# Who splits the expert weights and activations: GpSimd's share moves to VectorE and ScalarE in a routed feed-forward stage

## What was changed

ScalarE now writes the high part of three of the four pairs itself, by running the same two activations a second time from PSUM into `hid_part[0]`. VectorE drops the cast for these pairs and takes over the low part of the first weights from GpSimd: one piece before pair 0 and one before pair 1, for tile k+1 instead of k+2. GpSimd keeps only its transfers. ScalarE now waits at each pair also for layer 2 of the tile before, which reads `hid_part[0]`; the semaphore `hidden` counts pairs and no longer single activations.

```diff
+    BY_ACT = HPAIRS - 1
...
-            def split(k):
-                if k == 1:
-                    pool.wait_ge(w1_lo, PIECES)
-                for c in range(PIECES):
-                    pool.wait_ge(w1_hi, PIECES * k + c + 1)
-                    if k >= 2:
-                        pool.wait_ge(layer1, KF * (k - 1))
-                    nc.gpsimd.tensor_tensor(piece(w1_part[k % 2][1], c), piece(w1[k % 2], c),
-                                            piece(w1_part[k % 2][0], c).bitcast(F32), ALU.subtract).then_inc(w1_lo, 1)
-
             fetch(0)
             fetch(1)
-            split(1)
             for k in range(NT):
                 if there(k - 1):
                     send(k - 1)
                     if there(k + 1):
                         fetch(k + 1)
-                if there(k + 2):
-                    split(k + 2)
...
-                for f in range(KF):
-                    act.wait_ge(layer1, KF * k + f // 2 * 2 + 2)
+                for p in range(HPAIRS):
+                    act.wait_ge(layer1, KF * k + 2 * p + 2)
                     if k:
-                        act.wait_ge(hid_lo, HPAIRS * (k - 1) + f // 2 + 1)
-                    nc.scalar.activation(hid[:, f, :], psh[f // 2][:, f % 2, :], ACT.Relu, bias=b1[par][:, f:f + 1]
-                                         ).then_inc(hidden, 1)
+                        act.wait_ge(hid_lo, HPAIRS * (k - 1) + p + 1)
+                        act.wait_ge(layer2, k)
+                    for out in (hid, hid_part[0]) if p < BY_ACT else (hid,):
+                        for f in (2 * p, 2 * p + 1):
+                            last = nc.scalar.activation(out[:, f, :], psh[p][:, f % 2, :], ACT.Relu,
+                                                        bias=b1[par][:, f:f + 1])
+                    last.then_inc(hidden, 1)
...
+            def first_low(k, c):
+                w = w1[k % 2] if k else g.w1_first
+                dve.wait_ge(w1_hi, PIECES * k + c + 1)
+                nc.vector.tensor_tensor(piece(w1_part[k % 2][1], c), piece(w, c),
+                                        piece(w1_part[k % 2][0], c).bitcast(F32), ALU.subtract).then_inc(w1_lo, 1)
...
                 for p in range(HPAIRS):
                     two = slice(2 * p, 2 * p + 2)
-                    dve.wait_ge(hidden, KF * k + 2 * p + 2)
-                    nc.vector.tensor_copy(hid_part[0][:, two, :], hid[:, two, :]).then_inc(hid_hi, 1)
-                    dve.wait_ge(hid_hi, HPAIRS * k + p + 1)
+                    if k and there(k + 1) and p < PIECES:
+                        first_low(k + 1, p)
+                    dve.wait_ge(hidden, HPAIRS * k + p + 1)
+                    if p >= BY_ACT:
+                        nc.vector.tensor_copy(hid_part[0][:, two, :], hid[:, two, :]).then_inc(hid_hi, 1)
+                        dve.wait_ge(hid_hi, k + 1)
                     nc.vector.tensor_tensor(hid_part[1][:, two, :], hid[:, two, :],
                                             hid_part[0][:, two, :].bitcast(F32), ALU.subtract).then_inc(hid_lo, 1)
...
+                if k == 0:
+                    for c in range(PIECES):
+                        first_low(1, c)
```

More of the change, by code:

```diff
@@ L1760, in _ @@
                 if k >= 2:
-                    sp.wait_ge(hidden, KF * (k - 1))
+                    sp.wait_ge(hidden, HPAIRS * (k - 1))
                 sp.dma_start(b1[par][:], g.b1T[bass.ds(e, 1)].rearrange("o p k -> p (o k)")).then_inc(in_b1[par], 16)
@@ L1881, in finish @@
                 nc.vector.tensor_add(y[par], y[par], tokens[par][:, :, 0:D]).then_inc(y_ready, 1)
+            def first_low(k, c):
[3 more added lines that the diff above has]
+                                        piece(w1_part[k % 2][0], c).bitcast(F32), ALU.subtract).then_inc(w1_lo, 1)
             for c in range(PIECES):
-                dve.wait_ge(w1_hi, c + 1)
-                nc.vector.tensor_tensor(piece(w1_part[0][1], c), piece(g.w1_first, c), piece(w1_part[0][0], c).bitcast(F32),
-                                        ALU.subtract).then_inc(w1_lo, 1)
+                first_low(0, c)
             low_rows(0)
@@ L1925, in _ @@
                 for f in range(KF):
-                    if k:
-                        pe.wait_ge(hidden, KF * (k - 1) + (f + 1 if f % 2 else f + 2))
+                    if k and f % 2 == 0:
+                        pe.wait_ge(hidden, HPAIRS * (k - 1) + f // 2 + 1)
                     steps = [(c, a, b) for c in range(KD) for a, b in PARTS]
```

## The program it belongs to

```python
gate_logits = jnp.einsum('bsd,ed->bse', x, gate_w) + gate_b + expert_bias
top_idx = jnp.argmax(gate_logits, axis=-1)
out = jnp.zeros_like(x)
for e in range(NUM_EXPERTS):
    mask = (top_idx == e)[..., None].astype(x.dtype)
    h = jax.nn.relu(jnp.einsum('bsd,df->bsf', x, w1[e]) + b1[e])
    y = jnp.einsum('bsf,fd->bsd', h, w2[e]) + b2[e]
    out = out + mask * y
```

## The kernel as it stood

| | |
|---|---|
| median of 3 runs | 1952.33 us (1951.43 to 1961.14) |
| the profiled execution | 1960.23 us, of which the profile's span is 1958.2 us |
| busy: PE, DVE, ACT, POOL | 94%, 87%, 70%, 35% of the span |
| the expert stage | from about 1638 us of the span to its end |

### Profiler output for the unedited kernel

The page is one execution under the profiler, slowest core; times in us unless marked ns, Lnnn a source line. Parts: engine busy times, 40 slices in busy tenths (PEclk is TensorE's granted clock), DMA queues, the critical chain, the costliest instruction groups (busy, mean ns, idle before and its releaser), DMA issues. The chain is left out here.

```text
span 1958.2 us, 38705 instructions
## 1 busy us (share of the span) xinstructions
PE 1833.5 (94%) x15410; PEld 917.9 (47%) x15410; DVE 1695.2 (87%) x1822; ACT 1375.1 (70%) x2504; POOL 695.1 (35%) x456
## 2 busy tenths in 40 slices
PE   7976999999999999999999999999999875999996
PEld 4542333333333333333333333333333564999996
DVE  6779699999999999999999999999993464998886
ACT  1330688888888888888888888888887322665553
POOL 1115311152142125115113311611640035788884
PEclk8985699999999999999999999999999866999998
DMA  5755012321151142123114214211136335777771
GB/s 188 233 162 113 21 50 68 70 66 47 69 108 49 46 79 80 59 67 77 46 69 92 66 46 79 63 63 62 55 124 187 104 118 173 257 247 244 234 225 59
DMA packets 143428, 208.84 MB, mean 107 GB/s; under 512 B 42954, under 2 KB 88557, under 8 KB 141456
## 3 DMA queue, kind: packets, MB, share of 16 engines
q1 hardware_dynamic: 130992, 179.18, 32.0%
q0 software_dynamic: 7904, 18.80, 3.0%
q10 hardware_dynamic: 4352, 8.39, 1.2%
HBM read 123.15 MB, written 73.45 MB: 100 GB/s over the span
## 5 line engine op out<-in xcount | busy, mean ns | idle before, releaser
L1244 DVE TENSOR_REDUCE att_mx<-att_PM 128x2 f32<-128x1024 f32 x1024 | 1244.9, 1224 | 78.1 <-PE att_PM L1101 71.2
L1212 ACT ACTIVATE att_probs<-att_PS 128x512 f32<-128x512 f32 x2048 | 1111.7, 596 | 198.8 <-PE att_PS L1088 160.3
L1134 PE MATMUL att_PV<-att_probs,att_VU 128*32 128x256 f32 x8192 | 659.2, 394 | 7.8 <-ACT keep_sums L1233 6.2
L1088 PE MATMUL att_PS<-att_QE,K 50*128 50x512 f32 x2048 | 537.6, 500 | 2.0 <-ACT att_probs L1212 1.8
L1101 PE MATMUL att_PM<-K,QM 50*128 50x512 f32 x2048 | 440.4, 415 | 21.8 <-DVE att_mx L1244 15.0
L1088 PEld LDWEIGHTS att_PS<-att_QE,K 50*128 50x128 f32 x2048 | 203.9, 184 | 436.8 <-ACT att_probs L1212 413.7
L1134 PEld LDWEIGHTS att_PV<-att_probs,att_VU 128*32 128x32 f32 x8192 | 163.0, 108 | 371.1 <-issue 205.3
L978 POOL CAST att_mh<-att_m 128x16 fp32r<-128x16 f32 x32 | 6.3, 197 | 814.7 <-DVE att_m L1251 814.7
L1101 PEld LDWEIGHTS att_PM<-K,QM 50*128 50x128 f32 x2048 | 207.2, 192 | 44.3 <-DVE att_mx L1244 36.5
L1846 ACT ACTIVATE KS<-ffn_psh,ffn_b 128x256 f32<-128x256 f32 x184 | 77.0, 471 | 113.1 <-issue 76.7
L575 POOL TENSOR_TENSOR QM<-QS,QM 16x1024 fp32r<-16x1024 f32 x62 | 146.7, 2366 | 8.5 <-POOL QM L994 6.0
(11 more groups left out here) (211 smaller groups left out, 1706.4 us busy)
## 6 DMA issues: line engine op xcount, KB each, us to landing
H<-in_w SPq DMA_DIRECT2D x44, 1024.0 KB, 5.7
routed_rows<-att_filling SPq DMA_DIRECT2D x32, 1088.0 KB, 4.3
att_QE<-QM SPq DMA_DIRECT2D x32, 512.0 KB, 3.1
QS<-qkT SPq DMA_DIRECT2D x186, 64.0 KB, 2.4
KS<-qkT SPq DMA_DIRECT2D x42, 256.0 KB, 9.2
qkT<-KS ACTq DMA_DIRECT2D x16, 512.0 KB, 5.0
all_X<-routed_rows SPq DMA_DIRECT2D x23, 258.0 KB, 2.8
all_X<-in_x SPq DMA_DIRECT2D x4, 1024.0 KB, 9.6
```

Source lines behind the costliest of these rows:

```text
L1088: nc.tensor.matmul(PS[score_bank(i)][:], K[r % BODY // CHUNKS][rows, ab, kt * P:(kt + 1) * P], QE[r % 2][rows, ab, :], start=True, stop=Tr ...
L1134: last = nc.tensor.matmul(PV[32 * h:32 * h + VW, cols], VU[r // CHUNKS % 2][:, j, h, :], probs[:, j % SLOTS, h, cols], start=j == 0 and ha ...
L1212: nc.scalar.activation(probs[:, kt % SLOTS, h, :], PS[score_bank(i)][:], ACT.Exp).then_inc(exps, 1)
L1244: nc.vector.reduce_max(mx[:, r % 2, at:at + 2, kc], PM[bank][:], AX).then_inc(maxima, 1)
```

## Measured

The kernel now needs 1.3% less time.

The changed kernel takes 1931.02 us (median of 4 runs, 1926.96 to 1932.6) against 1953.8 us for the kernel before (4 runs, 1951.43 to 1961.14): a ratio of 0.9874, 95% interval 0.9843 to 0.9905 (worked out over the single runs; the two medians alone give 0.9883), or 22.8 us less. The time is 1.4 us from the forecast of 1932.4, inside the range, on the likeliest branch. The gain was forecast at 19.9 us, 2.9 less than measured; half of that doesn't show in the time, by luck, because a fourth run moved the median of the kernel before from 1952.33 to 1953.8. A later comparison (experiment 6) gave 1930.87 against 1952.53, ratio 0.9876 (0.9854 to 0.9898).

The account below looks back on a forecast made before the run. The prediction took VectorE's chain (`finish`, four pairs, then 30 TensorE matmuls) as the bound of the expert stage. Its terms, 19.5 + 0.5 - 0.1 = 19.9 us, off the median gave 1932.4 us, range 1927 to 1944.

Parts of the forecast that it names:

- the likeliest branch: The forecast itself, without any rival: 19.9 us off the median, 1932.4 us, chance 0.69.
- `finish` takes 0.70 + 0.72 + 0.72 = 2.14 instead of 4.55: VectorE's three passes at the tile's start: without GpSimd's subtractions, they end at 2.4 us into the tile.
- the odd tile became TensorE's own: Odd tile: TensorE's own work, 12.06 us, exceeds the new chain's 11.95, so TensorE sets that tile.
- both queues meet at 6.9: Pair 3 of a tile: VectorE is ready for it at 6.9 us and ScalarE gives it at 6.89.
- What they wait for beside GpSimd's two subtractions is therefore 2.43 us a tile, on the chain: VectorE's `finish`: (1.03 - 0.69) + (2.78 - 0.69) = 2.43 us a tile, to vanish with GpSimd's subtractions.
- both theories: Tile time before: theory 1, the prediction's, is `finish`, four pairs, 30 matmuls, hold fixed; theory 2 is GpSimd's round, 12.87 us.
- 20 tiles were put at 19.5 us: Steady tiles: two take 23.77 us instead of 25.72, so 1.95 less for two and 19.5 for 20.
- passing through ScalarE and TensorE in turn: Sign in the profile that the forecast is right: the chain of waits alternates between these engines, two tiles taking 23.8 us.
- +0.5 and -0.1 in the sum: Ends of the expert stage: 0.5 us gained at the start (tiles 0 and 1), 0.1 lost at the last tile.
- Rival A: ScalarE: a pair's first activation doesn't overlap the one before, 1937.3 us, chance 0.15; far end, no overlap, 1958, chance 0.04.
- Rival B: GpSimd's transfers beside VectorE's subtractions: sends hold VectorE 2 x 1.05 us a tile, 1969.5 us, chance 0.06.
- Rival C: Loads of weights arrive behind ScalarE's need in shorter tiles, taking half the gain: 1942 us, chance 0.06.

Follow-up runs that it names:

- experiment 6: Changed kernel with tile 1's two low parts made between tile 0's pairs: 1927.05 us, repeated 1927.29; the changed kernel measured again beside it: 1930.87.
- experiment 1: Changed kernel with VectorE making all four casts again, so only GpSimd's subtractions move to VectorE: 1947.51 us against 1952.96 for the kernel before, ratio 0.9974.
- experiment 2: Kernel before with three of four casts moved to ScalarE, GpSimd keeping its subtractions: 1957.23 us against 1952.96, ratio 1.0018.
- experiment 5: One extra GpSimd clearing a tile, 0.94 us, in both kernels: kernel before 1973.64 us (ratio 1.0119), changed kernel 1928.46 us (ratio 0.9883), against 1951.0.
- experiment 3: Kernel before with one of the two gathers of tokens and gates left out: 1967.51 us against 1952.96, ratio 1.0076.

## Afterwards

### Why the prediction was right

- **What goes.** The step "`finish` takes 0.70 + 0.72 + 0.72 = 2.14 instead of 4.55" came true (1761.31 to 1763.45), and the odd tile became TensorE's own. The even tile is built as forecast: low part, 0.06 us, 30 matmuls of 3.52 us in all (1769.12 to 1772.64), 8.07 + 3.52 = 11.59.
- **Why both halves are needed.** The forecast added VectorE's three changes in one sum and had both queues meet at 6.9. Taken apart, that is the main point: moving the subtractions alone gives 0.3% (experiment 1), moving the casts alone costs 0.2% (experiment 2), together they give 1.3%. The first half breaks GpSimd's round but fills VectorE's queue again; the second empties the queue, which has no use as long as the round lasts.
- **The step that was wrong in its reason.** "What they wait for beside GpSimd's two subtractions is therefore 2.43 us a tile, on the chain" took the hold for a cost of its own. By experiments 2 and 5 it is the remainder of GpSimd's round: 4.08 us when VectorE was early, 3.46 when GpSimd had 0.94 more to do. The number came out because the change takes away the round and the hold at once; for this change both theories give the same time, so the number doesn't speak for the reason that was given. The same reasoning, applied to the casts alone, had forecast 1934 us and met 1957.
- **The terms that were mis-sized.** 20 tiles were put at 19.5 us and gave 22.0, by 10 x (23.77 - 23.52). Half is the odd tile: 11.94 instead of 12.06, since the pace of the last 30 matmuls, 0.123 us, came from matmuls that had just waited, and without waits it is 0.120 (5.76 / 48). Half is the even tile, 11.58 instead of 11.71: its low part was ready at 8.01 and not at 8.15. The activations took 0.365 and not 0.37 each (0.07 in fourteen), the sum put 6.95, its figure for the odd tile, where its own for the even one was 6.9, and the last cast and low part took 1.15 with their gaps (1767.91 to 1769.06) where 1.20 was put. With these 0.14 us the chain of the even tile fell level with TensorE, so the chain "passing through ScalarE and TensorE in turn", named as a sign, was not to be seen in the profile.
- **Start and end.** +0.5 and -0.3 us measured, +0.5 and -0.1 in the sum.
- **Rival A** (ScalarE behind): an activation in a row took 0.365 us, not 0.40 or 0.47, and no pair was late for TensorE.
- **Rival B** (transfers hold VectorE): the issues and VectorE's line 1878 do run side by side. GpSimd's sends took 1.22 and 1.41 instead of 1.15 and 1.05 us, while VectorE's line 1878 took 1.22 us each beside them, and line 1857, mostly without them, 1.22 as well. It is GpSimd that takes longer, as the earlier trace rows had it, and GpSimd has 5.8 us to spare.
- **Rival C** (loads late): ScalarE waited for a load for 1.24 us, the sign that was named; but that wait isn't on the chain of these tiles, so the price of it there was nothing.

### What to carry to other kernels

Two engines that hold each other up at memory can close a round that no semaphore shows as a whole: look for an instruction that is longer than its size and ends just behind another engine's, and follow that other engine's queue once around until the round closes. Price the work on such a round by the round, not by the instruction that is held: shortening the held engine only lengthens the hold, and shortening the round may move the collision onto something worse. When work is moved to break it, count what the receiving engine gives up in the same step.

### What the runs showed of the hardware

- A GpSimd subtraction of two SBUF tensors held the VectorE instructions with two SBUF inputs that it met: `finish` for 2.43 to 4.08 us, `low_weights` for 4.3 (6.66 - 2.34). It also held a cast (5.37 us instead of 0.43, experiment 3). GpSimd clearings of about the same length held none of the passes of `finish` (0.69), but did hold VectorE's casts of 128 x 512, which took 3.98 us at worst and 0.71 in the mean instead of 0.43.
- Less work made the kernel slower: one gather less cost 0.76%, with GpSimd's subtractions meeting other instructions and with loads coming late.
- Matmuls of one shape took 276, 280 and 283 ns in the mean by the tensor that held their weights, at a granted clock of 1.00; the cause stays open.
